# Layer 0 attention: softmax sums packed over the partitions before they are inverted, rope products four units ahead, and the DMA queue in another order

### What is the reference?

```python
H, KV, DH = (16, 4, 64)
B, L, D = x.shape
G = H // KV
q = (x @ Wq).reshape(B, L, H, DH)
k = (x @ Wk).reshape(B, L, KV, DH)
v = (x @ Wv).reshape(B, L, KV, DH)
...
q = q * cos + _rotate_half(q) * sin
k = k * cos + _rotate_half(k) * sin
qg = q.reshape(B, L, KV, G, DH)
attn = jnp.einsum('bqkgd,bskd->bkgqs', qg, k) * scale
attn = jax.nn.softmax(attn, axis=-1)
out = jnp.einsum('bkgqs,bskd->bqkgd', attn, v).reshape(B, L, H * DH)
return out @ Wo
```

### What was edited?

- The sums of a pair of heads are made as four products of 32 output rows each (for each head the sum over three key tiles, and that over the last), beside each other in one bank, in place of four products of 64 rows that accumulate two by two.
- ScalarE copies the bank as before. Four DMAs then take one row of each quarter and lay it over 128 partitions, 4 numbers on each. VectorE adds the two parts of each head and inverts 128x8 numbers in one instruction. One DMA stores them in DRAM, and two read them back, each spread over 64 partitions.
- The rope products are made four units ahead, in steps 6 and 7, and added at the end of GpSimd's unit.
- The norm moves from step 0 to step 2, the output product from step 3 to step 4, ScalarE's copies of the high parts one step earlier.
- The DMAs of a unit are issued in the order of `sp_unit` below.

```diff
-SHARED0 = 3 + 2 + 2 * A_STEPS + 1
+SHARED0 = 4 + 2 + 2 * A_STEPS + 1
 SWAP = 32
+SUM_TILE = 32
+SUM_ROWS = P // SUM_TILE
...
+            sums = [sc.sb(f"sums{i}", [P, SEQ]) for i in range(2)]
+            packed = [sc.sb(f"packed{i}", [P, SUM_ROWS, TPS]) for i in range(2)]
+            packed_inv = [sc.sb(f"packed_inv{i}", [P, 2, TPS]) for i in range(2)]
             inv = [sc.sb(f"inv{i}", [P, SEQ]) for i in range(2)]
+            inv_scr = [sc.scratch(f"inv_scr{i}", [2, SEQ], F32) for i in range(2)]
             o_n = [sc.sb(f"o_n{i}", [P, SEQ]) for i in range(2)]
-            ones = sc.sb("ones", [P, A_DH])
+            ones = sc.sb("ones", [P, SUM_TILE])
...
-                rope, ahead, turn = at(b, p, 3), at(b, p, 2), at(b, p, 1)
+                rope, ahead, turn = at(b, p, Q_SLOTS), at(b, p, 2), at(b, p, 1)
                 out = [("turn", turn, 0)] if is_real(turn) else []
                 q = [("q", rope, 0)] if is_real(rope) else []
                 k = [("k", rope, 0)] if is_real(rope) and keyed(rope) else []
                 m = [("m", ahead, s) for s in range(A_STEPS)] if is_real(ahead) else []
-                return q + m[0:1] + k + m[1:2] + out + m[2:]
+                return m[0:2] + out + m[2:6] + q + m[6:7] + k + m[7:]
...
-                for h in range(2):
-                    nc.tensor.matmul(e_bank[(p + SUM_AT) % 2][half[h], :], ones[:, :], total[unit[1] % 2][:, h, :], start=True, stop=False)
-                for h in range(2):
-                    mm = nc.tensor.matmul(e_bank[(p + SUM_AT) % 2][half[h], :], ones[:, :], probs[unit[1] % 2][:, TPS - 1, h, :], start=False, stop=True)
+                for j in range(SUM_ROWS):
+                    src = total[unit[1] % 2][:, j // 2, :] if j % 2 == 0 else probs[unit[1] % 2][:, TPS - 1, j // 2, :]
+                    mm = nc.tensor.matmul(e_bank[(p + SUM_AT) % 2][SUM_TILE * j:SUM_TILE * (j + 1), :], ones[:, :], src, start=True, stop=True)
...
-                return {("turn", 0): 2, ("q", 0): 0, ("k", 0): 1}.get((use[0], use[2]), use[2])
+                return {("turn", 0): 2, ("q", 0): 6, ("k", 0): 7}.get((use[0], use[2]), use[2])
...
-                    if s == SUM_AT and is_real(at(b, p, -2)):
+                    if s == SUM_AT + 1 and is_real(at(b, p, -2)):
...
-            def dve_invert(dve, unit, i):
-                cols, piece = slice(i * SEQ // PIECES, (i + 1) * SEQ // PIECES), inv[unit[1] % 2]
-                dve.wait_ge(s_kept, number(unit) + 1)
-                nc.vector.reciprocal(piece[:, cols], piece[:, cols]).then_inc(inverted, 1)
+            def slot_rounds(unit):
+
+                return PAIRS // 2 * unit[0] + unit[1] // 2 + 1
+
+            def dve_invert(dve, unit):
+                i = unit[1] % 2
+                dve.wait_ge(sums_packed[i], 16 * SUM_ROWS * slot_rounds(unit))
+                nc.vector.tensor_reduce(packed_inv[i][:, :, :], packed[i][:, :, :].rearrange("p (h j) t -> p h t j", j=2), AX.X, ALU.add).then_inc(added, 1)
+                dve.wait_ge(added, number(unit) + 1)
+                nc.vector.reciprocal(packed_inv[i][:, :, :], packed_inv[i][:, :, :]).then_inc(inverted, 1)
 
             def dve_norm(dve, unit):
                 b, p = unit
-                dve.wait_ge(inverted, PIECES * (number(unit) + 1))
+                dve.wait_ge(inv_spread[p % 2], 32 * slot_rounds(unit))
...
-                    if 3 <= s < 3 + PIECES and is_real(last):
-                        dve_invert(dve, last, s - 3)
-                    if s == 0 and is_real(at(b, p, -2)):
+                    if s == 2 and is_real(at(b, p, -2)):
                         dve_norm(dve, at(b, p, -2))
+                    if s == 5 and is_real(last):
+                        dve_invert(dve, last)
...
-                    if s == 3 and is_real(rope):
+                    if s == 2 and is_real(rope):
                         act_q_high(act, rope)
-                    if s == 4 and is_real(rope) and keyed(rope):
+                    if s == 3 and is_real(rope) and keyed(rope):
...
-                wait_unit(act, normed, at(*unit, -2), 1, 1)
-                nc.scalar.copy(inv[p % 2][:, :], e_bank[(p + 1 + SUM_AT) % 2][:, :]).then_inc(s_kept, 1)
+                if is_real(at(*unit, -2)):
+                    act.wait_ge(sums_packed[p % 2], 16 * SUM_ROWS * slot_rounds(at(*unit, -2)))
+                nc.scalar.copy(sums[p % 2][:, :], e_bank[(p + 1 + SUM_AT) % 2][:, :]).then_inc(s_kept, 1)
...
-                rope = at(b, p, 3)
-                if is_real(rope):
-                    for what in "qk" if keyed(rope) else "q":
-                        pool_rope(pool, rope, numbered(b, p), what)
-                wait_unit(pool, s_ready, at(b, p, -2), 1, 1)
-                pool_total(pool, (b, p), 1)
+                rope, early = at(b, p, 3), at(b, p, Q_SLOTS)
                 if is_real(rope):
                     pool_q_low(pool, rope)
                     if keyed(rope):
                         pool_k_low(pool, rope)
+                wait_unit(pool, s_ready, at(b, p, -2), 1, 1)
+                pool_total(pool, (b, p), 1)
                 pool_total(pool, (b, p), 2)
+                if is_real(early):
+                    for what in "qk" if keyed(early) else "q":
+                        pool_rope(pool, early, numbered(b, p), what)
...
+            def sp_pack(sp, unit):
+                i = unit[1] % 2
+                sp.wait_ge(s_kept, number(unit) + 1)
+                for j in range(SUM_ROWS):
+                    sp.dma_start(packed[i][:, j, :], sums[i][SUM_TILE * j:SUM_TILE * j + 1, :].rearrange("o (c t) -> o c t", t=TPS)).then_inc(
+                        sums_packed[i], 16)
+
+            def sp_store(sp, unit):
+                i = unit[1] % 2
+                sp.wait_ge(inverted, number(unit) + 1)
+                sp.dma_start(inv_scr[i].rearrange("h (c t) -> c h t", t=TPS), packed_inv[i][:, :, :]).then_inc(inv_stored[i], 16)
+
+            def sp_spread(sp, unit):
+                i = unit[1] % 2
+                sp.wait_ge(inv_stored[i], 16 * slot_rounds(unit))
+                for h in range(2):
+                    sp.dma_start(inv[i][half[h], :], inv_scr[i][h:h + 1, :].to_broadcast([A_DH, SEQ])).then_inc(inv_spread[i], 16)
+
             def sp_unit(sp, b, p):
-                turn, rope = at(b, p, 1), at(b, p, 3)
-                if is_real(rope):
-                    for what in "qk" if keyed(rope) else "q":
-                        sp_swap(sp, rope, numbered(b, p), what)
-                if is_real(turn):
-                    sp_maxima(sp, use_of(numbered(b, p), "turn", 0), turn)
+                turn, rope, early, last = at(b, p, 1), at(b, p, 3), at(b, p, Q_SLOTS), at(b, p, -1)
                 if is_real(rope):
                     sp_place_high(sp, rope)
                     sp_place_low(sp, rope)
                     if keyed(rope):
                         sp_place_keys(sp, rope)
+                if is_real(turn):
+                    sp_maxima(sp, use_of(numbered(b, p), "turn", 0), turn)
+                if is_real(last):
+                    sp_pack(sp, last)
                 if is_real(rope) and keyed(rope):
                     sp_values(sp, rope)
+                if is_real(last):
+                    sp_store(sp, last)
+                if is_real(early):
+                    sp_swap(sp, early, numbered(b, p), "q")
+                if is_real(last):
+                    sp_spread(sp, last)
+                if is_real(early) and keyed(early):
+                    sp_swap(sp, early, numbered(b, p), "k")
```

More of the change, by code:

```diff
@@ L1882, in attention64 @@
             total = [sc.sb(f"total{i}", [P, 2, SEQ]) for i in range(2)]
+            sums = [sc.sb(f"sums{i}", [P, SEQ]) for i in range(2)]
+            packed = [sc.sb(f"packed{i}", [P, SUM_ROWS, TPS]) for i in range(2)]
+            packed_inv = [sc.sb(f"packed_inv{i}", [P, 2, TPS]) for i in range(2)]
             inv = [sc.sb(f"inv{i}", [P, SEQ]) for i in range(2)]
+            inv_scr = [sc.scratch(f"inv_scr{i}", [2, SEQ], F32) for i in range(2)]
             o_n = [sc.sb(f"o_n{i}", [P, SEQ]) for i in range(2)]
-            ones = sc.sb("ones", [P, A_DH])
+            ones = sc.sb("ones", [P, SUM_TILE])
             names = ("loaded v_ready v_kept set put taken q_added q_high q_low k_added k_high k_low e_ready exp_done pv_done "
-                     "pool_step summed s_ready s_kept inverted normed y_step y_kept q_swapped k_swapped")
+                     "pool_step summed s_ready s_kept added inverted normed y_step y_kept q_swapped k_swapped")
             (loaded, v_ready, v_kept, is_set, put, taken, q_added, q_high, q_low, k_added, k_high, k_low, e_ready, exp_done, pv_done,
-             pool_step, summed, s_ready, s_kept, inverted, normed, y_step, y_kept, q_swapped, k_swapped) = (sc.sem(n) for n in names.split())
+             pool_step, summed, s_ready, s_kept, added, inverted, normed, y_step, y_kept, q_swapped, k_swapped) = (sc.sem(n) for n in names.split())
```

(26 more changed lines are left out.)

### What does the profiler show before the change?

The page is one execution under the profiler, slowest core; times in us unless marked ns, Lnnn a source line. Parts: engine busy times, 40 slices in busy tenths (PEclk is TensorE's granted clock), DMA queues, the critical chain, the costliest instruction groups (busy, mean ns, idle before and its releaser), DMA issues. The chain is left out here.

```text
span 2280.6 us, 30505 instructions
## 1 busy us (share of the span) xinstructions
PE 1798.1 (79%) x9076; PEld 887.0 (39%) x9090; DVE 1653.5 (73%) x3703; ACT 987.9 (43%) x1947; POOL 762.7 (33%) x659
## 2 busy tenths in 40 slices
PE   4799999996556997669979947996756888739996
PEld 2344444443342335213344422335412233437775
DVE  3576777775556883489944867863568999779998
ACT  1334444442423663239841013761255766335552
POOL 2455555552130221300010131221015666434443
PEclk8899999997777997779998977996867998759998
DMA  4343443330004110331100032100010000020000
GB/s 126 92 94 88 97 93 89 92 79 12 17 9 142 44 37 2 115 94 38 37 3 0 0 114 75 46 23 5 17 40 17 0 0 0 11 83 1 0 0 19
DMA packets 98010, 105.64 MB, mean 46 GB/s; under 512 B 27650, under 2 KB 72196, under 8 KB 97252
## 3 DMA queue, kind: packets, MB, share of 16 engines
q1 hardware_dynamic: 97892, 104.18, 16.9%
HBM read 36.49 MB, written 19.92 MB: 25 GB/s over the span
## 5 line engine op out<-in xcount | busy, mean ns | idle before, releaser
L2214 ACT ACTIVATE l0a_core_probs<-bank 128x512 f32<-128x512 f32 x256 | 151.9, 598 | 185.0 <-PE bank L2128 177.5
L538 PE MATMUL bank<-stg_k_st,stg_q_st 48*128 48x512 bf16 (+3 forms) x768 | 172.0, 349 | 51.4 <-PEq L266 46.4
L2037 DVE TENSOR_REDUCE l0a_core_rowmax<-bank 128x1 f32<-128x512 f32 x256 | 169.3, 667 | 47.0 <-PE bank L2015 46.5
L1503 POOL TENSOR_TENSOR l3scan_hc<-l3scan_state,l3scan_c_sb 128x512 f32<-128x512 f32 x128 | 162.1, 1269 | 82.3 <-DVE l3scan_state L1485 73.0
L554 PE MATMUL bank<-stg_q_st,stg_k_st 64*128 64x512 bf16 (+3 forms) x768 | 165.6, 334 | 24.5 <-ACT l1a_core_probs L610 8.2
L1443 PE MATMUL bank<-l3scan_hc,ident 128*128 128x512 f32 x256 | 153.2, 689 | 30.1 <-DVE l3m_zs L1495 21.0
L591 DVE TENSOR_REDUCE l1f_core_rowmax<-bank 128x1 f32<-128x512 f32 x256 | 154.3, 671 | 10.0 <-PE bank L538 10.0
L2015 PE MATMUL bank<-l0a_core_k_hi,l0a_core_q_split 128*128 128x512 f32 x256 | 127.7, 508 | 42.2 <-DMA l0a_core_q_split<-l0a_core_q_rest 29.8
L610 ACT ACTIVATE l1f_core_probs<-bank 128x512 f32<-128x512 f32 x256 | 138.0, 602 | 44.3 <-PE bank L554 41.0
L1485 DVE TENSOR_TENSOR_SCAN l3scan_state<-l3scan_decay,bank 128x512 f32<-128x512 f32 x128 | 154.1, 1209 | 1.5 <-ACT l3scan_decay L1465 1.5
L1765 POOL TENSOR_TENSOR l3e_hid_lo<-l3e_hid,l3e_hid_hi 128x512 fp32r<-128x512 f32 x72 | 100.8, 1401 | 136.4 <-DVE l3e_hid_hi L1756 136.4
(11 more groups left out here) (495 smaller groups left out, 4078.1 us busy)
## 6 DMA issues: line engine op xcount, KB each, us to landing
l0a_core_q_t<-l0a_core_q_t SPq DMA_DIRECT2D x128, 64.0 KB, 2.0
l0a_core_q_split<-l0a_core_q_hi SPq DMA_DIRECT2D x64, 128.0 KB, 2.3
l0a_core_q_max<-l0a_core_q_hi SPq DMA_DIRECT2D x64, 128.0 KB, 2.3
l0a_core_q_split<-l0a_core_q_rest SPq DMA_DIRECT2D x64, 128.0 KB, 2.3
l3g_w<-in_l3f_w SPq DMA_DIRECT2D x18, 256.0 KB, 5.9
l0a_core_k_t<-l0a_core_k_t SPq DMA_DIRECT2D x64, 64.0 KB, 2.0
l0a_core_k_lo<-l0a_core_k_rest SPq DMA_DIRECT2D x32, 128.0 KB, 2.3
stg_q_st<-l1a_q_scr SPq DMA_DIRECT2D x32, 96.0 KB, 2.5
```

Source lines behind the costliest of these rows:

```text
L538: nc.tensor.matmul(bank_of["m", n][:, 0:keys_to(qt)], q_st[g][half(r), j, qt * P:(qt + 1) * P], k_st[g][half(r), j, 0:keys_to(qt)], start= ...
L1503: nc.gpsimd.tensor_tensor(hc[n % HC_RING][:, :], state[n % RING][:, :], c_sb[n % RING][:, :], ALU.mult).then_inc(hc_done, 1)
L2037: ins = nc.vector.tensor_reduce(rowmax[p % 2][:, s:s + 1], src[:, :], AX.X, ALU.max)
L2214: nc.scalar.activation(probs[p % 2][:, kt, h, :], e_bank[(p + s + (s >= SUM_AT)) % 2][:, :], ACT.Exp, scale=scale).then_inc(exp_done, 1)
```

### What were the times without the change?

| | before |
|---|---|
| median of 3 runs | 2284.74 us (2282.33 to 2286.3) |
| profiled execution, its own time | 2282.32 us |
| its span in the trace | 2280.6 us |
| mean granted TensorE clock | 0.872 |
| busy over the whole span: PE / DVE / ACT / POOL | 79% / 73% / 43% / 33% |
| 100 us inside the stage (260 to 360 us): PE / DVE / ACT / POOL busy | 94.89 / 74.55 / 40.07 / 54.85 us |
| granted clock, DMA share and GB/s in the same 100 us | 1.00, 0.40, 93 |

### Faster or slower?

Run time went up by 6.2%.

| kernel | median, us | against the kernel before, 95% interval |
|---|---|---|
| before | 2285.52 | |
| changed | 2429.05 (2427.29 to 2430.91) | 1.0625 [1.0608, 1.0642] |

The changed kernel is 143.5 us slower, over 32 units 4.5 us each. All of it lies in the stage that was changed: ScalarE's last copy into `l0a_yT`, which ends the loop of units, starts at 548.9 us before and at 691.9 us after.

What follows compares the result with a forecast made beforehand. SyncE's in-order DMA queue was taken to bound each unit: 13.8 us of issues plus 2.2 us of round trip make 16.0 us against 15.0 us; one us more over 32 units is 32 us, giving 2317 us, between 2252 and 2345.

Steps and rivals of the forecast that it cites:

- the direction: Whole kernel: slower by over 0.2%, chance 0.66; faster by over 0.2% had 0.26, within 0.2% had 0.08.
- TensorE loses one group of sum products, VectorE four reciprocals; alone about 1 us a unit would go.: Per unit TensorE saves 1.03 us, VectorE four reciprocals of 0.94 us; if TensorE set pace, 32 times about 1 us.
- Four issues take 2.46 us; the seven new ones fill the in-order queue.: SyncE queue: 0.615 us an issue; seven more make 22.5 on average (26 with keys, 19 without), 13.8 us a unit.
- A round trip inside the queue, 16.0 us a unit, a closed chain on one engine: 32 us more.: SyncE queue: store waits for packs' landing and inverse, swap for the rope product; 2.2 us plus issues, 16.0 us a unit.
- VectorE also stands still at step 5 for the packs, and its row maxima hold the shared banks.: VectorE at step 5 waits for the packs, and its row maxima hold shared banks TensorE needs; given no separate size.

### Why the direction was right and the size wrong

Predicted were 2317 us, between 2252 and 2345 us, and measured 2429.05 us: slower, as forecast, but by 143.5 us and not by 32 us.

**What made the kernel slower.** The main cause is that VectorE, which works in a fixed order, waits in step 5 of a unit for four packs (the DMAs that lay the sums over the partitions), and the in-order DMA queue issues these only after eight other transfers, or ten in every second unit. With that one wait taken away, everything else kept, the kernel took 2349.0 us in place of 2429.1 us; with only the order of the queue changed, the packs ahead of the placements and the maxima, it took 2328.6 us. The second cause is the queue itself: seven more issues a unit, paid even when no engine waits for the data in its own unit. Taking parts away one after another gives the account:

| step | median, us | difference |
|---|---|---|
| before | 2286 (2285.5 to 2286.8 beside the different runs) | |
| shorter work of TensorE and VectorE, ropes four ahead, no transfers | 2251.3 | -35 |
| + seven issues a unit of 16 bytes each, none awaited | 2310.0 | +58.7 |
| + their full size | 2332.5 | +22.5 |
| + the norm waits for this unit's spread | 2349.0 | +16.4 |
| + VectorE waits for the packs (the changed kernel) | 2429.1 | +80.1 |

The shares hold for this order of adding; the waits hang together, and another order would share them out otherwise. The direction of the forecast does not rest on luck: the seven transfers alone cost 81.2 us, more than the 35 us that the shorter work saved.

**"TensorE loses one group of sum products, VectorE four reciprocals; alone about 1 us a unit would go."** Right. The sums took 1.8 us of TensorE before and 1.0 us after, 0.8 us less where 1.03 us was said, and without the transfers the kernel took 2251.3 us, 35 us less than before, or 1.1 us a unit.

**"Four issues take 2.46 us; the seven new ones fill the in-order queue."** Right in the price and in the average. The four packs took 2.46 us as well, and the queue issued for 14.0 us a unit where 13.8 us was said. The split into 26 issues in a unit with keys and 19 in one without was misread: in the new order the placements of a key head and its swaps fall into neighbouring units, so the units have 23 and 22. Sending 16 bytes in each of the seven cost 58.7 us. The Trainium skill, DMA: Bandwidth & Descriptors, section Issuing engines are not separate DMA queues, says that issuing from several engines only saves the sequencer's time to initiate a DMA, which it calls usually small relative to the DMA itself. By the traces here that time is 0.6 us against a landing at 2.0 to 2.3 us, small for one transfer; but 22 or 23 of them make the 14.0 us, in a loop that took 15.0 us before, and the measured cost decides.

**"A round trip inside the queue, 16.0 us a unit, a closed chain on one engine: 32 us more."** This is the step that failed. It took the queue alone for the chain that sets the pace: 13.8 us of issues, 2.2 us for the way from the packs through VectorE, and nothing for any other wait of the queue. The changed kernel took 20.0 us a unit, over 12 units: 14.0 us of issues; 2.9 us for that way (17.2 us of waiting for the inverse and 17.8 us for VectorE in front of the swaps); 3.0 us in which the queue stood at the start of its unit for ScalarE's copy of the high part (35.4 us); and 0.2 us of other waits. The first terms were mis-sized by 0.9 us together, as VectorE's part, put at 0.3 and 0.8 us, took 0.4 and 1.3 us in the unit read. The third was put at nothing, and it shows that the queue is not the closed chain. The chain that closes runs through ScalarE, the queue, VectorE and TensorE: ScalarE's copy of the high part in step 2, eight issues of the queue (5.2 us), four packs (2.5 us), the landing, VectorE's two small operations and the rope product (together 3.2 us from the last pack's end), then TensorE's steps 7, 0, 1 and 2 up to the next copy (9.1 us): 20.0 us, measured from 386.04 to 406.03 us, where the unit before took 15.0 us.

That the kernel with the packs first took 16.2 us a unit (mean from 200 to 440 us), near the 16.0 us of the forecast, is chance: there the queue issued for 14.5 us and waited 1.7 us, most of it (18.7 of 25.3 us) for ScalarE's copy of the sums and none of it for the inverse.

**"VectorE also stands still at step 5 for the packs, and its row maxima hold the shared banks."** The mechanism was named and given no term. It was the largest: 53.8 us of VectorE's waiting in 12 units, 4.5 us each, behind it 44.1 us of TensorE's, and 80.1 us of the kernel's time. The bank that TensorE waited for was that of the rope product, not one of the row maxima. The size could be had from durations of before: twelve issues of 0.615 us, eight ahead and the four packs, and 1.4 us more until the last pack lands make 8.8 us (two issues more in every second unit), against the two or three steps of about 1.9 us that lie between step 2 and step 5. That leaves 3 to 5 us, an estimate.

**What no step spoke of.** TensorE's clock. Before the gap it was granted 1.00; in the 8.1 us after 3.5 us with almost no matmul it was granted 0.65 on average, between its two levels of 1.2 and 2.4 GHz, and the same product of scores took 0.63 us where it takes 0.40 us. The rates before and after the change are 1.00 and 0.84 in the same 100 us. The Trainium skill, TensorE: Matmul & The Clock Gate, section What's actually happening, says that the slow rate is the default and activity releases it; the trace agrees: in the kernel before, where TensorE is busy for 94 to 95% of the time, the clock stays at 0.98 to 1.00 from 160 to 460 us of the span. The products from the end of the gap to the next transposition took 7.75 us, and 5.56 us in the kernel without the transfers, whose clock was 1.00. So of the 5.0 us by which the unit grew, some 2.2 us are the low clock's: an estimate from one unit of each kernel, as no run holds the clock and keeps the gap. The gap itself was 3.3 us in that unit.

### What carries over to other kernels?

A short operation on an in-order engine that waits for a DMA is priced by what stands behind it in that engine's order, and the DMA by what stands ahead of it in its queue: follow the ring through all engines until it returns to its start, and do not stop at the one queue that is fullest. Count the issues of the DMA queue for a round of the loop and multiply them by the duration of one (0.6 us here) before adding small transfers. The queue of the kernel before was busy for 9.5 us of a unit of 15 us; seven issues more took it to 14.0 us, and they cost 58.7 us even at 16 bytes each. A small operation that is gained by three rounds of dependent transfers has to be placed so that each of its waits comes later than the slowest way through the queue. And transfers go into the queue at the time at which their data is ready, not behind others: moving the four packs ahead of the placements and the maxima gave back 100.4 of 143.5 us. Even so the packing did not pay here, as that kernel still took 2328.6 us against 2286.5 us. No run sent the added transfers from another engine's queue.

### What did the runs show that was not expected?

A pack of 128 pieces of 16 bytes, 2 KB in all, took 0.60 us to issue and 2.1 us to land (medians), much as a swap of 32 rows of 2 KB did (0.59 and 2.0 us). Cut to one piece of 16 bytes its issue still took 0.57 us. The read of one row in DRAM into 64 partitions took 2.9 us to land, and its issue fell from 0.59 to 0.28 us when it moved 16 bytes. The landing of the other transfers did not change with some 32,000 added packets (130,267 against 98,010): 2.0 us for the swaps of q and 2.3 us for the placements before and after.
